# Token mixtures of two layers in 32x32 blocks on TensorE

**Profile.** One profiled execution on the slowest core, in us unless ns is written; L12 is line 12 of the kernel. 1 busy time (PEld: TensorE's weight loads), 2 busy tenths in 40 slices (PEclk: granted clock), 3 DMA queues, 4 the chain that ended last, 5 costly groups with the idle time before them and its releaser, 6 DMA issues.

```text
span 992.8 us, 17612 instructions
## 1 busy us (share of the span) xinstructions
PE 843.4 (85%) x6452; PEld 564.1 (57%) x6452; DVE 523.2 (53%) x936; ACT 513.7 (52%) x950; POOL 77.3 (8%) x64
## 2 busy tenths in 40 slices
PE   6969989679978986889889899978898889768994
PEld 4828765355545544277776578534555465533884
DVE  5954555733337569535610544557223655885365
ACT  4823446267753559344367353552776155764531
POOL 0000000001100000003620000000011000000066
PEclk9979999799998999799989899998999989889997
DMA  8674000008630000013478600000466000000034
GB/s 237 206 315 163 2 1 1 0 6 151 113 73 1 12 1 1 1 44 112 171 236 314 286 1 2 2 1 1 83 131 116 12 2 1 1 1 1 1 139 202
DMA packets 41577, 77.93 MB, mean 78 GB/s; under 512 B 1424, under 2 KB 34448, under 8 KB 35088
## 3 DMA queue, kind: packets, MB, share of 16 engines
q1 hardware_dynamic: 39184, 59.96, 16.7%
q0 software_dynamic: 2304, 16.78, 9.1%
HBM read 56.55 MB, written 20.19 MB: 77 GB/s over the span
## 4 chain that ended last, share of the span: by engine, by line
PE 48%; issue 27%; DVE 12%; ACT 8%; POOL 3%; DMA 1%; POOLq 0%; DVEq 0%; SPq 0%; ACTq 0%
PE bank_a L430 6%; PE bank_v L430 4%; PE bank_v L669 4%; ACT big L1045 3%; PE bank_a L426 3%; PE bank_v L595 3%; PE bank_a L453 3%; POOL big L1133 3%; PE bank_v L854 2%; PE bank_a L486 2%; DVE big L1555 2%; PE bank_a L577 1%; PE bank_v L563 1%; ACT big L1042 1%; PE bank_v L426 1%
## 5 line engine op out<-in xcount | busy, mean ns | idle before, releaser
L1524 DVE COPY h1w<-bank_v 128x512 f32<-128x512 f32 x64 | 39.8, 684 | 104.3 <-PE bank_v L694 104.3
L1133 POOL TENSOR_TENSOR big<-big 128x512 f32<-128x512 f32 x44 | 63.1, 1458 | 384.2 <-DVE big L1621 384.2
L775 PE MATMUL bank_a<-cst,big 128*128 128x128 f32 x256 | 43.0, 306 | 23.7 <-DVE big L1555 22.2
L1458 DVE BATCH_NORM_STATS2 bn<-big 128x6 f32<-128x512 f32 x64 | 44.4, 694 | 35.2 <-ACT big L1059 19.5
L1621 DVE TENSOR_TENSOR big<-bank_a,big 128x512 f32<-128x512 f32 x64 | 40.9, 684 | 38.9 <-PE bank_a L886 38.9
L1042 ACT ACTIVATE big<-bank_a,sm 128x512 f32<-128x512 f32 x64 | 43.5, 680 | 33.5 <-PE bank_a L430 33.5
L430 PE MATMUL bank_a<-big,m1s 128*128 128x512 f32 x128 | 59.2, 605 | 0.0
L1009 ACT ACTIVATE za<-big 128x512 f32<-128x512 f32 x64 | 40.4, 631 | 35.1 <-DVE big L1442 17.0
L1126 POOL DMA_DIRECT2D big<-x x16 | 14.0, 874 | 526.6 <-ACT big L1045 526.6
L775 PEld LDWEIGHTS bank_a<-cst,big 128*128 128x128 f32 x256 | 31.1, 154 | 36.7 <-issue 18.7
L1045 ACT ACTIVATE big<-big,sm 128x512 f32<-128x512 f32 x64 | 51.7, 808 | 0.0
(11 more groups left out here) (396 smaller groups left out, 1889.5 us busy)
## 6 DMA issues: line engine op xcount, KB each, us to landing
big<-x SPq DMA_DIRECT2D x16, 1024.0 KB, 16.9
big<-x POOLq DMA_DIRECT2D x16, 1024.0 KB, 7.9
out<-big SPq DMA_DIRECT2D x16, 1024.0 KB, 3.9
za<-x SPq DMA_DIRECT2D x16, 512.0 KB, 3.9
zb<-x SPq DMA_DIRECT2D x16, 512.0 KB, 4.2
head_tables<-big SPq DMA_DIRECT2D x1, 3328.0 KB, 28.3
big<-head_tables SPq DMA_DIRECT2D x1, 3328.0 KB, 12.0
col<-cols SPq DMA_DIRECT2D x1, 869.0 KB, 4.8
```

The costliest lines, as they stand in the source:

```text
L775: last = tr(A(n)[:, N * j:N * j + N], big2[:, at:at + N], ident)
L1133: tt(dst, dst, tile_rows(big1, g), ALU.add).then_inc(out_pool.sem, 1)
L1458: ins = v.bn_stats(bn[:, 6 * g:6 * g + 6], src[:, TILE * g:TILE * g + TILE])
```

**Old kernel.**

| | us |
|---|---|
| median of 3 runs (lowest, highest) | 997.22 (990.21, 997.88) |
| the profiled execution, its time | 994.54 |
| the profiled execution, its span | 992.8 |
| busy: TensorE | 843.4 (85%) |
| busy: VectorE | 523.2 (53%) |
| busy: ScalarE | 513.7 (52%) |
| stretch 212 to 278 (first pass): TensorE / VectorE / ScalarE busy | 59.08 / 16.09 / 49.22 of 66.00 |
| stretch 322 to 362 (second pass): TensorE / VectorE / ScalarE busy | 38.85 / 22.20 / 21.95 of 40.00 |
| granted TensorE clock in these two stretches | 1.00 and 1.00 |

**Task.**

```python
attn = attn.reshape(b * (C // 4), 4, H, W)          # groups of 4 tokens
h0 = instance_norm(attn, norm2_w, norm2_b)
h1 = fno_layer(h0, mix_wr[0], mix_wi[0], mix_bias[0], mix_sw[0], mix_sb[0], (H, W), norm=True, act=True)
h2 = fno_layer(h1, mix_wr[1], mix_wi[1], mix_bias[1], mix_sw[1], mix_sb[1], (H, W), norm=True)
out = instance_norm(h2, mon_w, mon_b) + attn

def fno_layer(x, wr, wi, bias, sw, sb, out_hw, norm, act):
    skip = jnp.einsum('bihw,oi->bohw', x, sw) + sb[:, None, None]     # the token mixture, 4x4 for each group
    xf = spectral_conv(x, wr, wi, bias, out_hw)                       # 32 x 16 low modes
    if norm:
        xf = instance_norm(xf)
    y = xf + skip
    return gelu(y) if act else y
```

**Patch.** The mixture of a group becomes sixteen matmuls of 32x32 blocks instead of four of 128x128: block r of a tile's rows goes to the PSUM partitions of block r turned by (n + j) mod 4 quarters, so that the four tiles of a group use all sixteen pairs of row and column blocks. The result of the first layer therefore lies turned; the tables' row order, the forward transform's columns, the copies of the inverse and the bias follow it, and the second layer turns back. The scaling of y goes from ScalarE to VectorE.

```diff
 def row_order():
-    return np.array([16 * (c // 4) + 4 * j + c % 4 for c in range(TILES) for j in range(4)])
+    return np.array([16 * (4 * (c // 16) + (c // 4 - j) % 4) + 4 * j + c % 4 for c in range(TILES) for j in range(4)])
+def turned(n, j):
+    return (n + j) % 4
+def chunk_of(n, j, s):
+    return 16 * (n // 4) + 4 * turned(n, j) + s
+def runs(n, j):
+    cut = 32 * turned(n, j)
+    whole = [(slice(0, N - cut), slice(cut, N))]
+    return whole + [(slice(N - cut, N), slice(0, cut))] if cut else whole
...
+                def layer_tiles(banks, units, done, full, weights, image, n, back):
+                    low_modes(banks, units, done, n)          # the 16 small matmuls, chunks by chunk_of
+                    for r in range(4):
+                        for j in range(4):
+                            g = 4 * n + j
+                            src, dst = r, (r + (-turned(n, j) if back else turned(n, j))) % 4
+                            rows, to = slice(32 * src, 32 * src + 32), slice(32 * dst, 32 * dst + 32)
+                            last = mm(banks(units + j)[to, :], weights[rows, rows], image[rows, TILE * g:TILE * g + TILE],
+                                      start=False, stop=True, skip_group_check=True)
+                            if r == 3:
+                                last.then_inc(full.sem, 1)
...
-                    if k:
-                        mm(V(n)[:, 2 * N:2 * N + 1], W("skip")[:, 0:N], sm[:, 33:34], start=True, stop=True)
+                    for q in range(4 * k):
+                        mm(V(n)[:, 2 * N + q:2 * N + q + 1], W("skip")[:, N - 32 * q:2 * N - 32 * q], sm[:, 33:34],
+                           start=True, stop=True)
...
-                        tiles(A, p1_unit("tile", 4 * group), act_done, act_full, m1s[:, :], big1, group)
+                        layer_tiles(A, p1_unit("tile", 4 * group), act_done, act_full, m1s[:, :], big1, group, False)
...
-                        for j in range(4):
-                            last = mm(A(n)[32 * j:32 * j + 32, :], K("f2w"), h1w[:, TILE * j:TILE * j + TILE],
-                                      start=True, stop=True)
+                        for part in range(2):
+                            for j in range(4):
+                                if part >= len(runs(k, j)):
+                                    continue
+                                to, run = runs(k, j)[part]
+                                dst = A(n)[32 * j:32 * j + 32, :].rearrange("p (s t) -> p s t", t=N)
+                                src = h1w[:, TILE * j:TILE * j + TILE].rearrange("p (s t) -> p s t", t=N)
+                                last = mm(dst[:, :, to], K("f2w"), src[:, :, run], start=True, stop=True,
+                                          skip_group_check=True)
...
-                        tiles(A, group_unit("p2", n, 0), act_done, act_full, W("skip")[:, N:2 * N], big2, n)
+                        layer_tiles(A, group_unit("p2", n, 0), act_done, act_full, W("skip")[:, 2 * N:3 * N], big2, n, True)
...
 # ScalarE, inverse (VectorE likewise)
-                        nc.scalar.activation(zb[:, TILE * q:TILE * q + TILE], A(AU(f"inv{k}", u))[:, :], ACT.Copy).then_inc(act_done.sem, 1)
+                        for run, to in runs(q, 0) if k == 1 else runs(0, 0):
+                            ins = nc.scalar.activation(dst[:, :, to], src[:, :, run], ACT.Copy)
+                        ins.then_inc(act_done.sem, 1)
...
 # ScalarE, first pass
-                    nc.scalar.activation(dst, src, func, bias=sm[:, 39:40] if kind == "tile" else 0.0).then_inc(act_done.sem, 1)
-                    if kind == "tile":
-                        at = slice(TILE * k, TILE * k + TILE)
-                        nc.scalar.activation(big1[:, at], big1[:, at], ACT.Identity, bias=sm[:, 49:50], scale=sm[:, 28:29])\
-                            .then_inc(y_scaled.sem, 1)
+                    turn = 96 + turned(k // 4, k % 4)
+                    nc.scalar.activation(dst, src, func, bias=gs[:, turn:turn + 1] if kind == "tile" else 0.0)\
+                        .then_inc(act_done.sem, 1)
...
 # VectorE, first pass
-                for g in range(TILES):
-                    dve.wait_ge(vec_full.sem, vec_full.full(b, VU("h1t", g)))
-                    v.tensor_copy(h1w[:, TILE * (g % 4):TILE * (g % 4) + TILE], V(VU("h1t", g))[:, :]).then_inc(vec_done.sem, 1)
+                for g in range(TILES + 4):
+                    if g < TILES:
+                        at = slice(TILE * g, TILE * g + TILE)
+                        dve.wait_ge(act_done.sem, act_done.emptied(b, p1_unit("tile", g)))
+                        ts(big1[:, at], big1[:, at], ay, sm[:, 49:50], ALU.mult, ALU.add).then_inc(y_scaled.sem, 1)
+                    if g >= 4:
+                        k = g - 4
+                        dve.wait_ge(vec_full.sem, vec_full.full(b, VU("h1t", k)))
+                        v.tensor_copy(h1w[:, TILE * (k % 4):TILE * (k % 4) + TILE], V(VU("h1t", k))[:, :]).then_inc(vec_done.sem, 1)
```

More of the change, by code:

```diff
@@ L54 @@
 COL_PARTS = [("n2w", 1), ("n2b", 1), ("monw", 1), ("monb", 1), ("lng", 1),
-             ("lnb", 1), ("kq", 256), ("mix", 512), ("mixrev", 64), ("skip", 256),
+             ("lnb", 1), ("kq", 256), ("mix", 512), ("mixrev", 64), ("skip", 384),
              ("wz", 256), ("wg", 128), ("wab", 256), ("bab", 2), ("mixsb", 2)]
@@ L416, in inverse, with low_modes @@
                     pe.wait_ge(vec_done.sem, vec_done.emptied(b, VU(f"inv{k}", 7)))
-                def tiles(banks, units, done, full, weights, image, n, table=K("inv2")):
+                def low_modes(banks, units, done, n, table=K("inv2")):
                     for j in range(4):
@@ L424, in tiles @@
                         for j in range(4):
-                            quarter = slice(32 * j, 32 * j + 32)
-                            mm(banks(units + j)[:, N * s:N * s + N], zb[quarter, N * (4 * n + s):N * (4 * n + s) + N],
+                            quarter, at = slice(32 * j, 32 * j + 32), N * chunk_of(n, j, s)
+                            mm(banks(units + j)[:, N * s:N * s + N], zb[quarter, at:at + N],
                                table[quarter, :], start=s == 0, stop=False, skip_group_check=True)
+                def layer_tiles(banks, units, done, full, weights, image, n, back):
[9 more added lines that the diff above has]
+                                last.then_inc(full.sem, 1)
+                def tiles(banks, units, done, full, weights, image, n, table):
+                    low_modes(banks, units, done, n, table)
                     for j in range(4):
@@ L757, in _ @@
                 pe.wait_ge(vec_done.sem, vec_done.free(b, n))
-                mm(V(n)[:, 0:1], W("skip")[:, N:2 * N], sm[:, 43:44], start=True, stop=True).then_inc(vec_full.sem, 3)
+                mm(V(n)[:, 0:1], W("skip")[:, 2 * N:3 * N], sm[:, 43:44], start=True, stop=True).then_inc(vec_full.sem, 3)
                 mix(1)
@@ L763, in _ @@
                     if n % 2:
-                        tiles(V, group_unit("p2", n, 0), vec_done, vec_full, W("skip")[:, N:2 * N], big2, n)
+                        layer_tiles(V, group_unit("p2", n, 0), vec_done, vec_full, W("skip")[:, 2 * N:3 * N], big2, n, True)
                     else:
-                        tiles(A, group_unit("p2", n, 0), act_done, act_full, W("skip")[:, N:2 * N], big2, n)
+                        layer_tiles(A, group_unit("p2", n, 0), act_done, act_full, W("skip")[:, 2 * N:3 * N], big2, n, True)
                 for g in range(TILES):
@@ L921, in inverse @@
                         q = 2 * (u - 4)
-                        nc.scalar.activation(zb[:, TILE * q:TILE * q + TILE], A(AU(f"inv{k}", u))[:, :], ACT.Copy).then_inc(act_done.sem, 1)
+                        dst = zb[:, TILE * q:TILE * q + TILE].rearrange("p (s t) -> p s t", t=N)
+                        src = A(AU(f"inv{k}", u))[:, :].rearrange("p (s t) -> p s t", t=N)
+                        for run, to in runs(q, 0) if k == 1 else runs(0, 0):
+                            ins = nc.scalar.activation(dst[:, :, to], src[:, :, run], ACT.Copy)
+                        ins.then_inc(act_done.sem, 1)
                 for j in range(16):
@@ L1289, in inverse @@
                         q = 2 * (u - 4) + 1
-                        v.tensor_copy(zb[:, TILE * q:TILE * q + TILE], V(VU(f"inv{k}", u))[:, :]).then_inc(vec_done.sem, 1)
+                        dst = zb[:, TILE * q:TILE * q + TILE].rearrange("p (s t) -> p s t", t=N)
+                        src = V(VU(f"inv{k}", u))[:, :].rearrange("p (s t) -> p s t", t=N)
+                        for run, to in runs(q, 0) if k == 1 else runs(0, 0):
+                            ins = v.tensor_copy(dst[:, :, to], src[:, :, run])
+                        ins.then_inc(vec_done.sem, 1)
                 dve.wait_ge(stored_high.sem, stored_high.at(b, 16))
@@ L1486, in _ @@
                 dve.wait_ge(vec_full.sem, vec_full.full(b, n))
```

(8 more changed lines are left out.)

**Effect.** New time over old: 0.9426, so faster.

The changed kernel takes 938.12 us (median of 4 runs, 936.96 to 939.10) against 995.92 us (990.21 to 997.88) of the kernel before beside it: ratio 0.9426, 95% interval 0.9395 to 0.9458, so 57.8 us or 5.7% less. 937 us was predicted.

What follows compares the result with a forecast made beforehand. It took TensorE's round to bound the first mixture stage and ScalarE's evictions, after the change, the second: 997 - 31 - 30 + 1 = 937 us, range 920 to 960.

Steps and rivals of the forecast that it cites:

- The prediction took 1.3: Token mixture of a group, both passes: sixteen blocks working at once need 1.3 us instead of 3.63.
- the strongest rival that the prediction named: Mixture stays at 3.6 us, blocks overlapping only four at a time; kernel about 1003 us; no chance of its own given.
- The second pass: Plain eviction and statistics after the second mixture: a group falls from 4.73 to 2.7 us; 32 us gained, 30 kept.
- a reserve: Second mixture stage: of 32 us gained over sixteen groups, only 30 were counted.
- four evictions by ScalarE: Second mixture stage: four evictions of 0.68 us, 2.7 us per group, become the limit, above TensorE's 2.4.
- The first pass: First mixture with GELU, transposes and forward transform: 2.1 us less per group, 34 us in two batches, 31 kept.
- 6.8 predicted: First mixture stage: a new group takes 6.8 us as TensorE's round, instead of 8.95.
- all eight groups as full: First mixture stage: the 2.1 us gain was counted for eight groups in each of two batches, 34 us.
- the split copies and extra small products: Extra work that the change brings: about 1 us in all.

**Why the prediction was right, and where it was not.**

**The main cause.** The kernel gained 57.8 us because the token mixture takes a third of its time, and because ScalarE no longer scales y in the first pass; the two passes gained 26.6 and 33.8 us. The four products of a group's token mixture, 128x128 matrices with weights in 4x4 blocks alone, took 3.63 us; as sixteen products of 32x32, each on a part of TensorE of its own, they take 1.15 to 1.23 us. The prediction took 1.3, from the forward transform, whose eight instructions on four column parts with different data took 1.06 us. That it is the turning and not the small block is shown: with the same blocks left on their own quarters of rows and columns, four parts in use, the mixture took 3.57 us, the second pass 41.0 us a batch (41.5 before the change, 24.6 after), and the kernel 988.95 us. So the strongest rival that the prediction named, blocks that overlap only four at a time, is what unturned blocks do. The Trainium skill, TensorEngine Tiling (Array Packing), Tiling Modes, lists sixteen independent tiles of 32x32, and says under Key Properties that they can load weights and multiply in parallel. The 1.15 us agree with it.

**The second pass** was to gain 30 us (32 less a reserve) and gained 33.8 us in two batches. The mechanism was right, TensorE had been the only limit; the new round was slightly mis-sized: four evictions by ScalarE at 0.68 us each, 2.7 us, were taken as the limit, but four in a row take 2.42 us, since each begins before the last one's record ends. The limit that the chain of waits shows is VectorE's statistics, 19.4 us for 32 tiles (2.43 a group), hardly slower than ScalarE. The Trainium skill, TensorEngine Tiling (Array Packing), PSUM Bottleneck, says that after a fourfold speedup of TensorE the copying out of PSUM may become the limit. The trace agrees in kind (the mixture is 3.2 times as fast, and TensorE now idles 0.28 to 0.41 us for an eviction ahead of every second group), but the engine without a gap is the one that reads the evicted tiles.

**The first pass** was to gain 31 us and gained 26.6. The round was right: 6.46 us a group against 6.8 predicted and 8.95 before, TensorE's own round but for one GELU. Too much was counted: all eight groups as full. The first three, with none or only a part of the forward transform, took 6.8, 6.8 and 8.0 us before and gained 2.0, 0.5 and 2.0; the second gained so little because TensorE, after idling 2.60 us behind the first group's GELUs, ran its low modes and mixture at a mean clock of 0.56 (from 221.8 to 225.7 us). The four full rounds after them gained 2.5 us each. From the start of the last group on, the pass is 1.1 us longer than before: TensorE waits 2.71 us there for VectorE's copies, between which the scalings now stand.

Both parts of the change are needed here, which the prediction did not say. With the scaling of y moved to VectorE alone, the kernel took 985.88 us (9.6 less than the 995.49 beside it); with the turned blocks alone, y on ScalarE, 975.43 us (20.1 less): the second pass gained its whole 33.8 us, but the first was held at 9.06 us a group by ScalarE and even grew by 2.5 and 5.5 us, and the stretch ahead of it grew as in the changed kernel. Together they gave 57.8 us, 28 more than the sum of the two alone: in the first pass ScalarE's round of 9 us and TensorE's of 8 us both stood in the way, and each part removes one.

**The step that failed** is that the split copies and extra small products cost about 1 us in all. The stretch ahead of the first pass (Fourier mixture of layer 0 and its inverse transform) grew by 7.5 us in two batches. With one bias product instead of four and the copies of the inverse whole (values that then differ), it fell back to 29.6 us, as before the change, and the kernel took 933.39 us. The products alone are 1.3 us a batch (1.86 instead of 0.58), the copies some 0.2; the rest is the clock: with them the mean granted clock from 181 to 196 us is 0.54 instead of 0.66, and that from 205 to 209.5 us 0.62 instead of 1.00, so that the inverse transform takes 7.05 instead of 5.62 us. The lower clock comes with the products and not with the split copies, which start behind both stretches, at 212.66 us: with the four products and whole copies, in the kernel whose blocks are not turned, the clock fell in one batch (0.57 and 0.67; 33.0 us for the stretch ahead) and stayed as before the change in the other (0.66 and 1.00; 30.5 us). In three kernels with one product it stayed in all six batches; with four it fell in five of six. What decided the sixth stays open.

**What the sum left out** is the stretch between the two passes (transposes, second Fourier mixture, inverse transform), which the change does not touch: it is 1.6 and 2.9 us shorter after, with a clock of 0.95 instead of 0.91 in the first batch. With the scaling of y alone moved, it was as short (36.2 and 36.4 us); why the clock is higher there is not shown. That the time came within 1.1 us of the prediction is therefore partly luck: the gains of the two passes were off by -4.4 and +3.8 us, and the extras, 6.5 us dearer than predicted, were met by the 4.5 us that this stretch gave.

**What to carry to other kernels.**

Where weights are zero outside of small blocks on the diagonal, cutting them into 32x32 gains nothing while every block stays on its own quarter of rows and columns; turn the outputs of four tiles against one another so that all sixteen parts get a block, and let tables and later reads undo the turn. Then look for the next round at once: here the first pass gained nothing until ScalarE was rid of the scaling too. And count the clock where a serial stretch gets a few small matmuls more: here 1.3 us of them, with 0.2 us of split copies, cost 3.8 us a batch.

**What the runs showed of the hardware.**

- Thirty-two float32 instructions of 32x32x512, two for each of sixteen parts, took 1.15 to 1.16 us at full clock; with eight for each of four parts they took 3.57 to 3.64 us. On sixteen parts all four row blocks of one tile write the same PSUM bank, each to its own quarter of the partitions, and that slowed nothing that the trace shows.
- Where TensorE's work became shorter and its round did not, its clock fell in some groups: with turned blocks and y on ScalarE, groups of 9.1 us at 1.00 stood beside one of 10.3 us at 0.67, while the same groups before the change had 1.00 throughout. In the changed kernel's first pass, here are the low modes (L444) and mixture (L457) of the group that ran right after an idle stretch, and those of the next group at full clock (start us, us, engine, line, operation, out<-in, count, idle time before):

```profile
221.85 1.79 PE L444 MATMUL bank_a<-cst,zb 32*128 32x128 f32 x32 [2.60 <-ACT big L1090]
...
223.56 2.01 PE L457 MATMUL bank_a<-big,m1s 32*32 32x512 f32 x32
...
228.18 1.17 PE L444 MATMUL bank_a<-cst,zb 32*128 32x128 f32 x32 [0.67 <-ACT big L1090]
...
229.28 1.16 PE L457 MATMUL bank_a<-big,m1s 32*32 32x512 f32 x32
```

- A `TENSOR_SCALAR` of 128x512 float32 in SBUF on VectorE took 542 ns, more than half of the 753 ns of the 128x1024 one; between two copies it cost 0.45 us.
